# A Perceiver block on 8 cores: the weight splits leave GpSimd, Wo and W2 become native 32-bit products

## Chip, cores and metric

One Trainium2 chip, 8 of its cores. Each of the four batches goes to two cores, which repeat its work up to the last product, and there each works out half of the columns. The cores share nothing while they run. The metric is the device time in microseconds of the slowest core, median of the runs.

## What is computed

```python
x, ctx = (4, 128, 512), (4, 2048, 256)          # float32
x = cross_attention(layernorm(x), ctx)          # 16 heads of 32
x = causal_attention(...)                       # 8 heads of 128, low-rank keys and values
for l in range(6):                              # local transformer
    q, k, v = split(x_shifted @ Wqkv[l])        # 512 x 3072, 16 heads of 64
    q, k = rotary(l2norm(q)), rotary(l2norm(k))
    x = x + softmax(q @ k.T, masked) @ v @ Wo[l]    # 1024 x 512
    xn = layernorm(x_shifted) * g[l] + b[l]
    a, gate = split(xn @ W1[l] + b1[l])         # 512 x 2730
    x = x + (a * gelu(gate)) @ W2[l] + b2[l]    # 1365 x 512
```

The products are wanted in float32 accuracy.

## The kernel before

The first 193 us are the two attentions (`two_attentions`), the rest six equal layers (`local_transformer`). A core holds 128 rows of x, one to a partition.

**Weights.** A layer's weights are 17 chunks, at most 128 x 4 x 512 (1 MB): six of Wqkv (0 to 5), two of Wo (6, 7), six of W1 (8 to 13: gate 0, value 0, gate 1, value 1, gate 2, value 2), three of W2 (14 to 16). Chunk c of the next layer is called c + 17 in the tables. Each chunk goes through a ring of 9 slots. SyncE issues the loads in order, and a load waits until the chunk 9 before it has been used (line 1226). The first seven chunks of layer 0 are loaded and split in the attentions before it. Behind chunk 5 of each layer SyncE also issues the biases and scales (`load_layer`, line 1249: three of 256 KB and one of 1365 KB, spread over the partitions).

**Split products.** A weight chunk is split in two: ScalarE rounds `raw` into `hi` (`split_hi`, L1173, two halves of a chunk), and VectorE or GpSimd write `raw - hi` over `raw` as `lo` (`split_lo`, L1179, four pieces of a chunk of 128 x 512). The stationary operand is split likewise, and a product is high*high, high*low and low*high: three one-pass matmuls (L1706, L1707, L1714). For Wo and W2 each chunk is multiplied in two halves of 256 columns (`unit_by_halves`).

**Order.** Each engine runs a list written out by hand: `ATTENTION_PE`, `ATTENTION_ACT`, `ATTENTION_DVE`, `ATTENTION_POOL` and the steps in `layer`. The entries ("split", place) look up in `SPLIT_HI`, `SPLIT_LO_DVE` and `SPLIT_LO_POOL` which pieces are split at that place. An instruction's wait holds up everything behind it on its engine; `split_hi` waits for the chunk to have landed. ScalarE's places are, in order: "start", "x" (behind the turned x), "rot0" (between `rows` 0 and `norms` 0), "rot1", "rot3", "v0", "exp01", "v1", "p1", "wo", then "ln" and "g0" ahead of the first Gelu, "h0" behind it, "g1" ahead of the second, "h1" behind it, "g2" ahead of the third, "h2", "down".

A layer: the chunks k0, q0, k1, q1 are multiplied, each followed by a copy and squares (`rows`, ScalarE), the norm (`norms`), rotary factors on VectorE and GpSimd and three Newton steps; the heads are turned by TensorE (L1771), scores (L1786), Exp, division, turn, values (L1807) and Wo. Then the layer norm (L1547 to L1576), turn (L1838), W1, Gelu, the product of the halves (L1601), turn (L1857), W2.

## Time and profile before

| | us |
|---|---|
| median of 3 runs | 740.29 |
| lowest, highest | 737.58, 749.5 |
| span of the profiled execution, slowest core | 729.7 |
| spans of the 8 cores | 725.0 to 729.7 |
| mean granted TensorE clock, by core | 0.920 to 0.932 |
| GpSimd's last split in the attentions ends, layers begin | 190.1, 193.0 |
| x turned at the start of layers 1 to 5 | 277.7, 369.7, 461.7, 553.6, 646.0 |

How to read it: the span is that of one execution, from its first to its last instruction, and the median has some 10.6 us around it. DVE is VectorE, ACT ScalarE, PE TensorE, PEld its weight loads, POOL GpSimd, SPq SyncE's DMA queue. L1179 is a line of the kernel. Landing is the time from a DMA's issue until its semaphore is told.

### The profile page before, as it was taken

Reading aid. Unit: us, or ns where it says so; the run is one execution under the profiler, and the core shown is the slowest. Engines: PE = TensorE matmul, PEld = TensorE weight load, DVE = VectorE, ACT = ScalarE, POOL = GpSimd, SP = SyncE. Lnnn points to the kernel's source line nnn. Section 1 sums busy time; section 2 is a strip of 40 time slices with the busy share of each in tenths; the row PEclk is TensorE's granted clock in tenths of the full one; section 3 lists DMA queues with packets and bytes.
Section 4 is the critical chain, followed back from the end, with each engine's and each line's share of the span. In section 5 each row is a group of like instructions: output and inputs, shape, how many; then the busy total and the mean of one; then the engine's idle time right before and its main releaser. Section 6 shows DMA issues by size and latency. Waiting matters only on the chain. (4 is left out here: it accounts for less than half of the span.)

```text
span 729.7 us, 10208 instructions; the slowest of 8 cores (725.0 to 729.7 us)
## 1 busy us (share of the span) xinstructions
PE 586.2 (80%) x3559; PEld 463.2 (63%) x3559; DVE 561.4 (77%) x868; ACT 423.9 (58%) x882; POOL 442.8 (61%) x335
## 2 busy tenths in 40 slices
PE   7998969997887878688786877868778777787778
PEld 4886746655676676565765757657576565665557
DVE  3657857837496897959979599795998968989686
ACT  3234857855258663586635857358573585635752
POOL 0000000026547994879948799587995779957786
PEclk9999989998999998999989999898999899988999
DMA  7337899751198599724997358981588725897110
GB/s 207 97 77 148 193 283 242 257 176 57 38 284 294 148 283 280 251 86 139 267 294 235 110 162 253 287 279 57 165 265 253 259 78 170 265 284 247 34 44 7
DMA packets 73255, 137.83 MB, mean 189 GB/s; under 512 B 7491, under 2 KB 20845, under 8 KB 70998
## 3 DMA queue, kind: packets, MB, share of 16 engines
q1 hardware_dynamic: 73206, 137.19, 63.4%
q8 instruction: 29, 0.48, 0.3%
q14 instruction: 20, 0.16, 0.1%
HBM read 123.68 MB, written 0.13 MB: 170 GB/s over the span
## 5 line engine op out<-in xcount | busy, mean ns | idle before, releaser
L1179 POOL TENSOR_TENSOR ring_raw_as<-ring_raw,ring_hi 128x512 fp32r<-128x512 f32 (+2 forms) x249 | 349.5, 1439 | 68.5 <-ACT ring_hi L1173 68.5
L1173 ACT CAST ring_hi<-ring_raw 128x1024 fp32r<-128x1024 f32 (+2 forms) x184 | 174.0, 998 | 0.3
L1179 DVE TENSOR_TENSOR ring_raw_as<-ring_raw,ring_hi 128x512 fp32r<-128x512 f32 (+3 forms) x125 | 159.1, 1316 | 1.3 <-ACT ring_hi L1173 1.3
L1706 PE MATMUL proj<-ring_hi,xt 128*128 128x512 f32 (+1 forms) x288 | 123.3, 429 | 3.1 <-issue 1.4
L1707 PE MATMUL proj<-ring_raw_as,xt 128*128 128x512 f32 (+1 forms) x288 | 117.9, 410 | 0.0
L295 POOL TENSOR_TENSOR ring_raw_as<-ring_raw,ring_hi 128x1024 fp32r<-128x1024 f32 x9 | 23.9, 2688 | 138.1 <-ACT ring_hi L461 138.1
L1714 PE MATMUL proj<-ring_hi,xt 128*128 128x512 f32 (+1 forms) x288 | 78.8, 393 | 0.0
L1706 PEld LDWEIGHTS proj<-ring_hi,xt 128*128 128x128 f32 x288 | 59.7, 207 | 18.7 <-issue 5.7
L1707 PEld LDWEIGHTS proj<-ring_raw_as,xt 128*128 128x128 f32 x288 | 60.1, 209 | 10.2
L1714 PEld LDWEIGHTS proj<-ring_hi,xt 128*128 128x128 f32 x288 | 55.5, 199 | 10.2
L604 DVE TENSOR_REDUCE chunkmax<-score_a 128x1 f32<-128x512 f32 x64 | 43.4, 686 | 18.1 <-PE score_a L778 18.1
L1278 ACT CAST xt<-turnb 128x256 fp32r<-128x256 f32 x24 | 8.9, 373 | 76.4 <-PE turnb L1724 34.1
L484 ACT ACTIVATE prob_a<-score_a,rowmax_a 128x512 f32<-128x512 f32 x64 | 43.7, 692 | 12.2 <-DVE rowmax_a L608 12.2
L1326 ACT ACTIVATE prob<-score,negmax 128x128 f32<-128x128 f32 x96 | 34.2, 375 | 26.1 <-DVE negmax L1517 26.1
L1405 POOL TENSOR_TENSOR turned_half<-straight,cur_tab 128x512 f32<-128x512 f32 x24 | 37.5, 1566 | 12.6 <-ACT straight L1295 12.4
L1771 PE MATMUL turnb<-ident,qkv_rows 128*128 128x128 f32 x96 | 16.1, 321 | 33.0 <-DVE qkv_rows L1196 33.0
L812 PE MATMUL turn_a<-ident,prob_a 128*128 128x128 f32 x256 | 42.0, 289 | 0.8 <-DVE probT_a L627 0.4
L1786 PE MATMUL score<-kD,qT 128*128 128x256 f32 x96 | 32.1, 467 | 7.1 <-ACT kD L1316 7.1
L812 PEld LDWEIGHTS turn_a<-ident,prob_a 128*128 128x128 f32 x256 | 30.5, 145 | 10.5 <-issue 6.9
L1771 PEld LDWEIGHTS turnb<-ident,qkv_rows 128*128 128x128 f32 x96 | 12.6, 162 | 37.8 <-DVE qkv_rows L1196 37.6
L1857 PE MATMUL turnb<-ident,prob 128*128 128x128 f32 (+1 forms) x66 | 12.3, 312 | 25.2 <-DVE prob L1601 24.8
L1786 PEld LDWEIGHTS score<-kD,qT 128*128 128x128 f32 x96 | 22.7, 244 | 15.0 <-issue 10.9
(240 smaller groups left out, 1331.3 us busy)
## 6 DMA issues: line engine op xcount, KB each, us to landing
ring_raw<-in_L_ffn_Wqkv_dram SPq DMA_DIRECT2D x36, 1024.0 KB, 7.6
ring_raw<-in_L_ffn_W_dram SPq DMA_DIRECT2D x34, 1024.0 KB, 13.1
ring_raw<-in_L_ffn_Wo_dram SPq DMA_DIRECT2D x12, 1024.0 KB, 17.5
ring_raw<-in_L_ffn_W_dram SPq DMA_DIRECT2D x12, 684.0 KB, 7.2
b1B<-in_L_ffn_b_dram SPq DMA_DIRECT2D x6, 1365.0 KB, 14.2
ring_raw_as<-ring_hi SPq DMA_DIRECT2D x16, 256.0 KB, 7.3
ring_hi<-ring_hi SPq DMA_DIRECT2D x14, 256.0 KB, 11.6
ring_raw<-in_L_ffn_W_dram SPq DMA_DIRECT2D x5, 512.0 KB
```

The costliest lines, as they stand in the source:

```text
L484: nc.scalar.activation(prob[:, h % 2, 512 * c:512 * c + 512], score_bank(h, c), ACT.Exp, bias=rowmax[:, h % 2:h % 2 + 1], accum_out=sums[: ...
L604: nc.vector.tensor_reduce(chunkmax[:, h % 2, c:c + 1], score_bank(h, c), AX.X, ALU.max).then_inc(chunkmax_ready, 1)
L812: ins = nc.tensor.transpose(turnb[:, c % 2, t * P:(t + 1) * P], prob[:, h % 2, at:at + P], ident[:])
L1173: ins = nc.scalar.copy(hi[g % RING][:, ts, 0:n], raw[g % RING][:, ts, 0:n])
L1179: ops.tensor_tensor(piece(lo, g, t), piece(raw, g, t), piece(hi, g, t).bitcast(F32), ALU.subtract).then_inc(done.sem, 1)
L1326: ins = nc.scalar.activation(prob[:, a, h], score[:, h], ACT.Exp, bias=negmax[:, a, h:h + 1], accum_out=psums[:, a, h:h + 1])
L1405: nc.gpsimd.tensor_tensor(turned_half[:, r % 2].rearrange("p (h d) -> p h d", h=HALF), straight[:, r % 2].rearrange("p (h d) -> p h d", h= ...
L1706: nc.tensor.matmul(dst, high(t)[r], hi[g % RING][r, t, cols], start=first and t == 0, stop=False)
L1707: nc.tensor.matmul(dst, high(t)[r], lo[g % RING][r, t, cols], start=False, stop=False)
L1714: ins = nc.tensor.matmul(dst, low(t)[r], hi[g % RING][r, t, cols], start=False, stop=last and t == count - 1)
L1771: ins = nc.tensor.transpose(dst[:, h * P:(h + 1) * P], rows[:, a, h * P:(h + 1) * P], ident[:])
L1786: ins = nc.tensor.matmul(score[:, 2 * h:2 * h + 2].rearrange("p h t -> p (h t)"), qT[:, h], kD[:, h].rearrange("p e t -> p (e t)"), start= ...
```

## The change

- Only VectorE subtracts: `SPLIT_LO` takes the place of the two tables, with one semaphore. GpSimd keeps the sines, the scaling of keys, the tables and a bias.
- Wo and W2 are not split. `whole_products` multiplies the raw chunk with the unsplit operand in native 32-bit form, in the same two halves. `mixT` and `hidT` are kept once, by ScalarE (`m1b` by VectorE), instead of as high and low parts.
- The chunks 6, 7, 14, 15, 16 are gone from the tables, and the places of all other pieces are chosen anew. Chunk 8 (gate 0) moves from "exp1" to "rot0"; chunk 17 (the next layer's k0) from "h1" to "ln"; chunk 18 to "g0" and "h0"; chunk 20 from "down" and the next layer's "start" to "h1".
- In the attentions before, chunk 6 is no longer split ahead.
- In `ATTENTION_DVE` some steps change places (`newton3` 3, `rotate` 3 and `scale` 1 stand ahead of `max` 0, 1).

```diff
-POOL_AHEAD = ((1, 0), (0, 1), (0, 0), (6, 0), (6, 1), (2, 1), (4, 0), (3, 0), (4, 1))
-
-
-DVE_PIECES = {0: (2, 3), 1: (2, 3), 2: (1, 2, 3), 3: (1, 2, 3), 4: (1, 2, 3), 5: (), 6: (), 7: (), 8: (), 9: (2, 3),
-    10: (1, 2, 3), 11: (2, 3), 12: (3,), 13: (), 14: (), 15: (3,), 16: (2,)}
-SPLIT_HI = {"start": [(3, 1)], "x": [(4, 0), (4, 1)], "rot0": [(5, 0)], "rot3": [(5, 1)], "exp0": [(6, 0), (6, 1)],
-    "v1": [(7, 0), (7, 1)], "exp1": [(8, 0), (8, 1), (9, 0)], "p1": [(9, 1)], "wo": [(10, 0), (10, 1), (11, 0)],
-    "ln": [(11, 1), (12, 0), (12, 1), (13, 0)], "g0": [(13, 1)], "h0": [(14, 0), (14, 1), (15, 0)], "g1": [(15, 1)],
-    "h1": [(16, 0), (16, 1), (17, 0), (17, 1), (18, 0)], "g2": [(18, 1)], "h2": [(19, 0), (19, 1)], "down": [(20,
-    0)]}
-SPLIT_LO_DVE = {"start": [(3, 2)], "x": [(3, 3), (4, 1), (4, 2), (4, 3)], "ln": [(9, 2), (9, 3), (10, 1), (10, 2),
-    (10, 3)], "g0": [(11, 2), (11, 3)], "h0": [(12, 3)], "h1": [(15, 3), (16, 2)], "g2": [(17, 2), (17, 3)], "h2":
-    [(18, 2), (18, 3), (19, 1)], "down": [(19, 2), (19, 3), (20, 1)]}
-SPLIT_LO_POOL = {"x": [(1, 1), (2, 0), (3, 0), (4, 0)], "rot1": [(5, 0)], "rot2": [(5, 1), (5, 2), (5, 3)],
-    "scores": [(6, 0), (6, 1), (6, 2), (6, 3), (7, 0), (7, 1), (7, 2), (7, 3), (8, 0), (8, 1), (8, 2), (8, 3), (9,
-    0), (9, 1), (10, 0), (11, 0), (11, 1)], "ffn": [(12, 0), (12, 1), (12, 2), (13, 0), (13, 1), (13, 2), (13, 3),
-    (14, 0), (14, 1), (14, 2), (14, 3), (15, 0), (15, 1), (15, 2), (16, 0), (16, 1), (17, 0), (17, 1), (18, 0)]}
+POOL_AHEAD = ((1, 0), (0, 1), (0, 0), (2, 1), (4, 0), (3, 0), (4, 1))
+
+
+SPLIT_HI = {"x": [(5, 0), (5, 1)], "rot0": [(8, 0)], "rot1": [(8, 1)], "rot3": [(9, 0)], "v0": [(9, 1)], "exp01": [(10, 0)],
+    "v1": [(10, 1)], "p1": [(11, 0), (11, 1)], "wo": [(12, 0), (12, 1), (13, 0)], "ln": [(13, 1), (17, 0), (17, 1)],
+    "g0": [(18, 0)], "h0": [(18, 1), (19, 0)], "g1": [(19, 1)], "h1": [(20, 0), (20, 1)], "g2": [(21, 0)], "h2": [(21, 1)]}
+SPLIT_LO = {"x": [(5, 0), (5, 1), (5, 2), (5, 3)], "turn1": [(8, 0)], "max0": [(8, 1)], "max1": [(8, 2), (8, 3), (9, 0)],
+    "div1": [(9, 1), (9, 2)], "p1": [(9, 3), (10, 0), (10, 1)], "wo": [(10, 2), (10, 3), (11, 0), (11, 1), (11, 2), (11, 3),
+    (12, 0), (12, 1)], "ln": [(12, 2), (12, 3), (13, 0), (13, 1), (13, 2)], "g0": [(13, 3), (17, 0), (17, 1)], "h0": [(17, 2),
+    (17, 3)], "g1": [(18, 0), (18, 1)], "h1": [(18, 2), (18, 3), (19, 0)], "g2": [(19, 1), (19, 2)], "h2": [(19, 3), (20, 0),
+    (20, 1), (20, 2)], "down": [(20, 3), (21, 0), (21, 1), (21, 2), (21, 3)]}
...
-ATTENTION_ACT = (("rows", 0), ("split", "rot0"), ("norms", 0), ("rows", 1), ("split", "rot1"), ("split", "rot2"),
-    ("norms", 1), ("split", "rot3"), ("rows", 2), ("split", "turn0"), ("rows", 3), ("split", "keys0"), ("norms", 2),
-    ("keys", 0), ("split", "v0"), ("split", "exp0"), ("norms", 3), ("values", 0), ("split", "exp01"), ("exp", 0, 0),
-    ("exp", 0, 1), ("split", "keys1"), ("values", 1), ("keys", 1), ("split", "v1"), ("exp", 1, 0), ("probs", 0),
-    ("exp", 1, 1), ("split", "exp10"), ("split", "p0"), ("split", "m00"), ("mix", 0, 0), ("split", "exp11"), ("mix",
-    0, 1), ("probs", 1), ("split", "exp1"), ("split", "p1"), ("split", "m10"), ("mix", 1, 0), ("mix", 1, 1),
-    ("split", "wo"))
-ATTENTION_DVE = (("sums", 0), ("halve", 0), ("straight", 0), ("newton1", 0), ("straight", 1), ("split", "rot0"),
+ATTENTION_ACT = (("rows", 0), ("split", "rot0"), ("norms", 0), ("rows", 1), ("split", "rot1"),
+    ("norms", 1), ("split", "rot3"), ("rows", 2), ("rows", 3), ("norms", 2),
+    ("keys", 0), ("split", "v0"), ("norms", 3), ("values", 0), ("split", "exp01"), ("exp", 0, 0),
+    ("exp", 0, 1), ("values", 1), ("keys", 1), ("split", "v1"), ("exp", 1, 0), ("probs", 0),
+    ("exp", 1, 1), ("mix", 0, 0), ("mix", 0, 1), ("probs", 1), ("split", "p1"), ("mix", 1, 0), ("split", "wo"))
+ATTENTION_DVE = (("sums", 0), ("halve", 0), ("straight", 0), ("newton1", 0), ("straight", 1),
     ("sums", 1), ("newton2", 0), ("halve", 1), ("rotate", 0), ("rotate", 1), ("newton1", 1), ("newton3", 0),
     ("newton2", 1), ("newton3", 1), ("scale", 0), ("sums", 2), ("halve", 2), ("queries", 0), ("straight", 2),
-    ("sums", 3), ("newton1", 2), ("rotate", 2), ("newton2", 2), ("halve", 3), ("straight", 3), ("split", "rot1"),
-    ("max", 0, 0), ("newton1", 3), ("newton3", 2), ("newton2", 3), ("negate", 0, 0), ("max", 0, 1), ("split",
-    "rot2"), ("split", "rot3"), ("split", "v0"), ("split", "max00"), ("split", "max01"), ("newton3", 3), ("rotate",
-    3), ("negate", 0, 1), ("scale", 1), ("queries", 1), ("split", "max0"), ("split", "div00"), ("split", "div0"),
-    ("invert", 0, 0), ("split", "max10"), ("divide", 0, 0), ("invert", 0, 1), ("split", "max11"), ("split", "max1"),
-    ("max", 1, 0), ("negate", 1, 0), ("divide", 0, 1), ("max", 1, 1), ("split", "div10"), ("invert", 1, 0),
-    ("negate", 1, 1), ("probs", 0), ("divide", 1, 0), ("invert", 1, 1), ("split", "m00"), ("split", "div11"),
-    ("divide", 1, 1), ("mix", 0, 0), ("mix", 0, 1), ("probs", 1), ("split", "div1"), ("split", "p1"), ("mix", 1, 0),
-    ("split", "m10"), ("split", "wo"), ("mix", 1, 1))
-ATTENTION_POOL = (("split", "x"), ("sines", 0), ("split", "rot0"), ("sines", 1), ("split", "rot1"), ("keys", 0),
-    ("sines", 2), ("split", "rot2"), ("sines", 3), ("split", "rot3"), ("keys", 1), ("split", "scores"))
+    ("sums", 3), ("newton1", 2), ("rotate", 2), ("newton2", 2), ("halve", 3), ("straight", 3),
+    ("max", 0, 0), ("newton1", 3), ("newton3", 2), ("newton2", 3), ("negate", 0, 0), ("newton3", 3), ("rotate", 3),
+    ("scale", 1), ("max", 0, 1), ("negate", 0, 1), ("split", "turn1"), ("queries", 1), ("split", "max0"),
+    ("invert", 0, 0), ("divide", 0, 0), ("invert", 0, 1), ("divide", 0, 1), ("max", 1, 0), ("negate", 1, 0),
+    ("max", 1, 1), ("negate", 1, 1), ("probs", 0), ("split", "max1"), ("invert", 1, 0), ("divide", 1, 0),
+    ("invert", 1, 1), ("divide", 1, 1), ("split", "div1"), ("probs", 1), ("split", "p1"), ("mix", 1, 1), ("split", "wo"))
+ATTENTION_POOL = (("sines", 0), ("sines", 1), ("keys", 0), ("sines", 2), ("sines", 3), ("keys", 1))
...
-    def low_pieces(by_dve, c):
-
-        return [t for t in range(npieces(c)) if (t in DVE_PIECES[c]) == by_dve]
-
-
-    pieces_done = {by_dve: np.cumsum([len(low_pieces(by_dve, g % NCH)) if g >= AHEAD else 0 for g in range(DEPTH * NCH)])
-                   for by_dve in (True, False)}
+    def in_two_parts(g):
+        return CHUNKS[g % NCH][0] in ("qkv", "gate", "value")
+
+
+    parted = np.cumsum([in_two_parts(g) if g >= AHEAD else 0 for g in range(DEPTH * NCH)])
 
     def halves_done(g, half):
-        return 2 * (g - AHEAD) + half + 1
+        return 2 * (int(parted[g]) - 1) + half + 1
+
+    def pieces_done(g):
+        return 4 * int(parted[g])
 
     def split_hi(act, g, half):
 
-        c = g % NCH
         if half == 0:
             act.wait_ge(slot_loaded[g % RING], landed(g))
-        if rows_of(c, 2 * half) < P:
-            ins = nc.scalar.copy(piece(hi, g, 2), piece(raw, g, 2))
-        else:
-            ts, n = slice(2 * half, 2 * half + 2), width(g)
-            ins = nc.scalar.copy(hi[g % RING][:, ts, 0:n], raw[g % RING][:, ts, 0:n])
-        ins.then_inc(hi_ready.sem, 1)
-
-    def split_lo(eng, ops, g, t, done):
-
-        eng.wait_ge(hi_ready.sem, halves_done(g, t // 2))
-        ops.tensor_tensor(piece(lo, g, t), piece(raw, g, t), piece(hi, g, t).bitcast(F32), ALU.subtract).then_inc(done.sem, 1)
+        ts, n = slice(2 * half, 2 * half + 2), width(g)
+        nc.scalar.copy(hi[g % RING][:, ts, 0:n], raw[g % RING][:, ts, 0:n]).then_inc(hi_ready.sem, 1)
+
+    def split_lo(dve, g, t):
+
+        dve.wait_ge(hi_ready.sem, halves_done(g, t // 2))
+        nc.vector.tensor_tensor(piece(lo, g, t), piece(raw, g, t), piece(hi, g, t).bitcast(F32), ALU.subtract
+                                ).then_inc(lo_ready.sem, 1)
...
-            def hidden_high(j):
+            def keep_hidden(j):
                 ts = SPAN_TILES[j]
                 full = [t for t in ts if t < FT - 1]
                 src = bank(f"h{j}").rearrange("p (k t) -> p k t", k=4)
                 act.wait_ge(turned.sem, turned.at(l, turn_no[f"h{j}"] + 1))
-                ins = nc.scalar.copy(hid_hi[:, ts[0]:ts[0] + len(full)], src[:, 0:len(full)])
+                ins = nc.scalar.copy(hidT[:, ts[0]:ts[0] + len(full)], src[:, 0:len(full)])
                 if len(full) < len(ts):
-                    ins = nc.scalar.copy(hid_hi[0:FTAIL, FT - 1], src[0:FTAIL, len(full)])
-                ins.then_inc(hidhi_ready.sem, 1)
+                    ins = nc.scalar.copy(hidT[0:FTAIL, FT - 1], src[0:FTAIL, len(full)])
+                ins.then_inc(turn_read_act.sem, 1)
...
-            def mix_low(a, g):
-                dve.wait_ge(mixhi_ready.sem, mixhi_ready.at(l, 2 * a + g + 1))
+            def keep_mix(a, g):
+                name = f"m{a}{'ab'[g]}"
+                dve.wait_ge(turned.sem, turned.at(l, turn_no[name] + 1))
                 ks = slice(4 * a + 2 * g, 4 * a + 2 * g + 2)
-                src = bank(f"m{a}{'ab'[g]}")[:, 0:256].rearrange("p (h t) -> p h t", h=2)
-                low(mixT_lo[:, ks], src, mixT_hi[:, ks]).then_inc(turn_read_dve.sem, 1)
+                src = bank(name)[:, 0:256].rearrange("p (h t) -> p h t", h=2)
+                nc.vector.tensor_copy(mixT[:, ks], src).then_inc(turn_read_dve.sem, 1)
...
-            if pieces_done[False][g]:
-                pe.wait_ge(lo_pool.sem, int(pieces_done[False][g]))
-            if pieces_done[True][g]:
-                pe.wait_ge(lo_dve.sem, int(pieces_done[True][g]))
             if g >= AHEAD:
-                pe.wait_ge(hi_ready.sem, halves_done(g, 1))
+                pe.wait_ge(lo_ready.sem, pieces_done(g))
+
+        def whole_products(dst, cols, rows, g, ready, first, last, between):
+
+            pe.wait_ge(slot_loaded[g % RING], landed(g))
+            count = npieces(g % NCH)
+            for t in range(count):
+                r = slice(0, rows_of(g % NCH, t))
+                if t % 2 == 0:
+                    ready(t // 2)
+                if t == count - 1:
+                    between()
+                ins = nc.tensor.matmul(dst, rows(t)[r], raw[g % RING][r, t, cols], start=first and t == 0, stop=last and t == count - 1)
+            return ins
...
-            def unit_by_halves(name, c, high, low, high_ready, low_ready, first, last, halves, between=lambda: None):
+            def unit_by_halves(name, c, rows, ready, first, last, halves, between=lambda: None):
 
                 if first:
                     bank_free(l, name)
                 for n, half in enumerate(halves):
                     dst = (out_of(name), side_bank)[half][:, 0:256]
-                    ins = products(dst, slice(256 * half, 256 * half + 256), high, low, l * NCH + c, high_ready, low_ready, first, last,
-                                   between=between if n else lambda: None)
+                    ins = whole_products(dst, slice(256 * half, 256 * half + 256), rows, l * NCH + c, ready, first, last,
+                                         between if n else lambda: None)
```

## Rows read from the trace of the kernel before

**Rows 1.** The page's first part: engine, busy us, share of the span, instructions.

```profile
PE 586.2 (80%) x3559; PEld 463.2 (63%) x3559; DVE 561.4 (77%) x868; ACT 423.9 (58%) x882; POOL 442.8 (61%) x335
```

**Rows 2.** The page's costliest groups: busy us, mean ns, idle us before, releaser.

```profile
L1179 POOL TENSOR_TENSOR ring_raw_as<-ring_raw,ring_hi 128x512 fp32r<-128x512 f32 (+2 forms) x249 | 349.5, 1439 | 68.5 <-ACT ring_hi L1173 68.5
L1173 ACT CAST ring_hi<-ring_raw 128x1024 fp32r<-128x1024 f32 (+2 forms) x184 | 174.0, 998 | 0.3
L1179 DVE TENSOR_TENSOR ring_raw_as<-ring_raw,ring_hi 128x512 fp32r<-128x512 f32 (+3 forms) x125 | 159.1, 1316 | 1.3 <-ACT ring_hi L1173 1.3
```

**Rows 3.** The view of tile ring_raw: count, ns min/median/max, first and last start.

```profile
L1179 DVE TENSOR_TENSOR ring_raw_as<-ring_raw,ring_hi x125: 677/1410/1829, 242.7 to 720.0; 128x512 fp32r<-128x512 f32 x112, 128x342 fp32r<-128x342 f32 x6, 85x512 fp32r<-85x512 f32 x5, 128x256 fp32r<-128x256 f32 x1
```

**Rows 4.** Timeline of VectorE in layer 3's norm: start us, us, instruction.

```profile
515.02 1.18 DVE L1570 SCALAR_TENSOR_TENSOR rstd<-step_tmp,rstd 128x1 f32<-128x1 f32 x1
```

**Rows 5.** Busy us by stage: stretch, length, PE, PEld, DVE, ACT, POOL, clock, DMA.

```profile
193.00:236.30 43.30, 36.59 (x213) 29.93 (x214) 28.22 (x64) 27.09 (x71) 24.23 (x22) 0.96 0.84 258
...
461.70:511.40 49.70, 40.86 (x215) 33.09 (x215) 36.32 (x68) 32.80 (x77) 34.00 (x25) 0.87 0.60 200
511.40:517.90 6.50, 3.65 (x19) 1.57 (x17) 5.50 (x12) 0.97 (x4) 6.50 (x9) 1.00 0.34 114
517.90:553.60 35.70, 26.20 (x147) 22.89 (x147) 33.99 (x34) 22.62 (x29) 33.70 (x23) 0.95 0.79 234
```

**Rows 6.** Timeline of TensorE: second scores' mask and products; W2 product by halves.

```profile
444.10 0.29 PE L1706 MATMUL proj<-ring_hi,hid_hi 128*128 128x256 f32 x1
...
445.53 0.28 PE L1706 MATMUL score<-ring_hi,hid_hi 128*128 128x256 f32 x1
...
483.92 1.03 PE L1786 MATMUL score<-kD,qT 128*128 128x256 f32 x4
484.78 0.38 PE L1780 MATMUL score<-mask,ident 128*128 128x512 bf16 x1
```

**Rows 7.** Timeline of TensorE: ends of units, turns of heads and hidden rows.

```profile
203.44 1.07 PE L1714 MATMUL proj<-ring_hi,xt 128*128 128x512 f32 x4
206.16 1.07 PE L1714 MATMUL proj<-ring_hi,xt 128*128 128x512 f32 x4
209.45 1.09 PE L1771 MATMUL turnb<-ident,qkv_rows 128*128 128x128 f32 x8 [2.22 <-DVE qkv_rows L1196]
...
451.25 0.87 PE L1857 MATMUL turnb<-ident,prob 128*128 128x128 f32 x3 [4.12 <-DVE prob L1601]
...
479.99 1.09 PE L1771 MATMUL turnb<-ident,qkv_rows 128*128 128x128 f32 x8 [3.07 <-DVE qkv_rows L1196]
```

**Rows 8.** The view of source line 1230 from 246 to 247 us: issue, landing.

```profile
L1230 SPq DMA_DIRECT2D ring_raw<-in_L_ffn_Wqkv_dram x1: 383/383/383, 246.6 to 246.6; - x1
...
DMA to landing us min/median/max: 6.2/6.2/6.2
```

**Rows 9.** The view of source line 1238 from 203 to 203.5 us: issue, landing.

```profile
L1238 SPq DMA_DIRECT2D ring_raw<-in_L_ffn_W_dram x1: 743/743/743, 203.1 to 203.1; - x1
...
DMA to landing us min/median/max: 16.0/16.0/16.0
```

**Rows 10.** Issues by time, each followed by its row of the DMA view (KB, landing).

```profile
266.77 0.43 SPq L1254 DMA_DIRECT2D b1B<-in_L_ffn_b_dram  x1
...
b1B<-in_L_ffn_b_dram SPq DMA_DIRECT2D x1, 1365.0 KB, 16.2
...
284.65 0.37 SPq L1238 DMA_DIRECT2D ring_raw<-in_L_ffn_W_dram  x1
...
ring_raw<-in_L_ffn_W_dram SPq DMA_DIRECT2D x1, 1024.0 KB, 13.2
...
474.23 0.37 SPq L1238 DMA_DIRECT2D ring_raw<-in_L_ffn_W_dram  x1
...
ring_raw<-in_L_ffn_W_dram SPq DMA_DIRECT2D x1, 1024.0 KB, 10.4
```

**Rows 11.** Timeline of ScalarE in layer 3: the squares of k0's rows.

```profile
469.35 0.60 ACT L1297 ACTIVATE prob<-proj 128x512 f32<-128x512 f32 x1
```

79 lines of the change are left out of this document (26 added, 53 removed).

## Prediction

> **What bounds the kernel now.** I read the views from the outside in. The page's first part [rows 1] shows no engine full: TensorE 80%, VectorE 77%, GpSimd 61%. The costliest groups [rows 2] are the halves of the weight split. ScalarE's rounding (L1173) waited 0.3 us in 184 instructions: every chunk had landed long before it was asked for. GpSimd's subtraction idled 68.5 us behind ScalarE. The same subtraction on VectorE took 1316 ns in the mean, but 677 ns at best [rows 3]. So VectorE is held for half the time of such an instruction; even a 128x1 multiplication takes 1.18 us beside GpSimd [rows 4]. The table by stage of a middle layer [rows 5] has 49.7 us of attention, 6.5 of norm and 35.7 of feed-forward, 92 in all. In the feed-forward VectorE is busy 33.99 of 35.7 us, TensorE 26.20. VectorE bounds that stage, beside GpSimd's 33.70. In attention no engine is full: it is a chain between engines.
>
> The Trainium skill says in SBUF — State Buffer, section "SBUF: two separate sides", that VectorE with two SBUF inputs and a GpSimd instruction hold one port pair as an exclusive lock. The trace agrees (677 against 1316 ns). Its consequence, that freeing the pair is worth all the excess, is rival 1 below.
>
> **What is removed.** GpSimd loses 44 subtractions per layer, TensorE one of three products for Wo and W2, ScalarE 10 of 34 halves. VectorE gets 48 pieces instead of 23. At the uncontended 0.60 to 0.68 us (0.42 for the 342 wide), 48 pieces are some 28 us per layer against 23 at 1.32 = 30 us now: no dearer, and its other two-input instructions get faster too. In the feed-forward stage: 20 pieces at 0.6, 6 at 0.42, 5 us for bias and product, 2 for the rest, so 21 us of 35.7. VectorE stops bounding it.
>
> **Native products.** The scores are native: four instructions of 256 columns (two products) start 0.86 us apart as a group, so 0.43 us a product [rows 6]. Three split products of 256 columns take a quarter of 1.43 us = 0.36 [rows 6]. Wo and W2 have 19 pieces in two halves, 38 x 0.07 = 2.7 us more TensorE per layer. The part of it that lies on the path is inside the stages below. Bounds: 0 if a wait hides it all, 2.7 at 2.4 GHz, 5.4 at 1.2 GHz.
>
> **The order of the splits is what costs.** ScalarE is in order, and `split_hi` waits for its chunk's landing. A load of chunk c is issued when chunk c-9 is used up. Now the splits run far behind the loads. In the new lists they run at the loads' heels:
>
> Feed-forward, layers 0 to 4. ("ln", 17) stands ahead of the first Gelu, and so does ("g0", 18). Chunk 17 can only be asked for when g0 (chunk 8) is done, 3.0 us after the stage's start (a product unit takes 2.72 us, [rows 7]). A lone 1 MB lands 6.2 us after its issue [rows 8], at 9.2. Chunk 18 follows it some 4 us later, at 13.3 (a queued megabyte takes 3.4 to 3.7 us, below). Split 1.0, table load and Gelu 1.9, product and semaphores 0.8: the first hidden rows are ready at 17.0. TensorE finishes g1 at 8.3 and then stands 8.7 us ahead of the turn, where before it waited 1. After 4.12 us of idleness three turns took 0.87 us where eight take 1.09 after 3.07 us [rows 7], so it comes back at 1.2 GHz for a while (the stages' granted clock, 0.87 to 0.95 [rows 5], shows such stretches); I add 2 us. h1 is done at 22.4. Its end releases chunk 20, which ("h1", 20) wants ahead of the last Gelu: landing 28.6, two halves and one kept tile to 31.1, then chunk 21 ("g2") landing 32.7, Gelu and product to 34.8. Turn, four pieces in two halves (3.4, or 4.8 with the slow start) and the first half of the last chunk (1.3): the next layer's rows are added at 42.0 against 35.7. **+6.3 us a layer, +31.5 for five.** Bounds: +3.5 if both landings come 1 us earlier and the clock stays up, +9 with later landings and a cold engine. Layer 5 has nothing to split in advance; VectorE's relief and the native products cancel, 0 (within -2 and +1).
>
> Attention. ("rot0", 8) stands between the first rows and their norm. Call L the landing of chunk 8. In layer 0 it is issued at 203.1 and takes 16.0 us [rows 9], so L = 219.1; the split is not ready for ScalarE before that, while the norm ran at 201. From L: split 1.0, norm 0.5, rows of q0 1.1, second half 1.0, norm 0.5, Newton steps and scaling 1.1: the heads are turned at L + 5.2 = 224.3 instead of 209.45 [rows 7]. Then v0, scores, v1 (8.8 us), keys' columns and second scores (4.2), and maxima, Exp, division and turns to the first output product (6.4 after the first scores). At the end VectorE has eight pieces ("wo", 4.4 us) ahead of the addition on which the shifted rows wait: 2.2 us. The stage ends at L + 34.9 = 254.0 against 236.3. **+17.7 us in layer 0.**
>
> In layers 1 to 5 the same load is queued behind the biases and Wo. In layer 1 the bias lands at 266.77 + 16.2 = 283.0 and the fourth megabyte after it at 284.65 + 13.2 = 297.9 [rows 10]: 3.73 us each, so chunk 8 at 294.2, 16.5 us after the layer's start at 277.7. In layer 3 the third megabyte after it lands at 474.23 + 10.4 = 484.6 [rows 10]; at 3.73 us each chunk 8 is there at 473.4, 11.7 after 461.7. ScalarE comes to that place about 8.3 us after the start (rows of k0 end at 469.95, [rows 11]), so it stands still 3 to 8 us. I take L = 15: the stage takes 49.9 us against 49.7, the stall eating what the freed VectorE wins behind it; with a colder clock **+0.5 a layer, +2.5**. Bounds: L = 11.7 gives -3.1 each, L = 17 and a cold TensorE +3.5.
>
> The norm between the stages has GpSimd's subtractions beside it (6.50 of 6.5 us busy, [rows 5]). Alone, its chain needs about 4.5 to 5: **-1.5 us, six times, -9** (bounds 0 and -2). Before the layers two GpSimd pieces of a split fall away, but TensorE's last products set that end: -0.5 (bounds 0 and -2).
>
> **Sum.** 31.5 + 17.7 + 2.5 - 9 - 0.5 = +42 us. On the profiled execution's 729.7 us span that is 772; what lies around it (740.29 - 729.7 = 10.6 against the median) makes it 782.
>
> The DMA page of the Trainium skill (DMA: Bandwidth & Descriptors, "Rules for kernel authors") says to issue early and wait on the semaphore late. This change moves the waits early, and no row of before has such a wait, so that rule points the same way as the list above. Its effect is the two stalls; it adds no further term.
>
> **Rivals.**
> 1. The relief decides (faster). If landings hide after all, attention is 45 us, the norm 5, the feed-forward is TensorE's 25.4: 16.5 us less in four layers, about 15 in the others, 740 - 80 = 660. For it: VectorE's 33.99 of 35.7. Against it: chunk 17 cannot be issued before g0 is done, in any order. It would need a megabyte to land in 2 us. 4%. It is the side to which the lock rule of the SBUF page leads.
> 2. The stalls are half as dear. It decides when chunk 8 lands under 10 us after a layer's start, and chunk 18 under 10 us after the stage's: attention -5 and feed-forward +1 in four layers, -5.5 each with the norm; +12 in layer 0, 0 to +3 elsewhere: about 733 to 750. 12%.
> 3. Worse: a cold TensorE in every restart (h1, the native products at 1.2 GHz are 0.86 us each), later landings since the loads, too, are asked for later. FFN +9, attention +3.5: 45 + 18 (layers 1 to 5) + 18 (layer 0) + 1 - 3 (norm at -0.5 each) = +79, about 820. 14%.
> 4. The new place does not hold ScalarE up, because its casts could go past a wait. In order, they cannot; 1%.
> The forecast, 782 us within its own bounds (+20 to +65): 69%.
>
> **Chances and range.** From 733 (rival 2's low end) upwards, the lower tenth ends at about 753 and the upper tenth at about 812. This kernel's measurement tells 2% apart. Below 725: rival 1 and a little of 2, 5%. Within 2% (725 to 755): most of 2, 9%. Slower: 86%.
>
> **What would show it.** ScalarE's L1173, idle 0.3 us before, should wait for DMA 20 us in layer 0 and 3 to 8 us in the others at "rot0", and some 8 us twice in each feed-forward of layers 0 to 4. TensorE's turns (L1857) should wait over 8 us per layer. GpSimd busy below 100 us; VectorE's split mean near 650 ns. The feed-forward stage should last 42 us, the norm 5. The prediction is wrong if chunk 8's and 17's waits are absent, or if those waits are there and TensorE does not stand for them.

## The result and the profile after

The changed kernel takes 828.35 us (median of 5 runs, 826.05 to 844.06) against 740.29: a ratio of 1.125, 95% interval 1.117 to 1.133. Slower, as forecast, but by 88 us and not 42, and above the range of 753 to 812. The profiled execution has a span of 824.2 us on its slowest core (799.5 on its fastest), 94.5 more than before. In some executions of every kernel here, two or more cores are granted a lower clock for a while and the time is some per cent longer; the ratios leave out executions that this made clearly longer.

From the page of the kernel after: its first part answers to [rows 1], its groups to [rows 2] (busy us, mean ns, idle us before, releaser):

```profile
PE 618.7 (75%) x3342; PEld 475.5 (58%) x3342; DVE 498.4 (60%) x965; ACT 369.9 (45%) x816; POOL 89.2 (11%) x84
...
L1153 ACT CAST ring_hi<-ring_raw 128x1024 fp32r<-128x1024 f32 (+1 forms) x132 | 127.3, 993 | 173.3 <-DMA ring_raw<-in_L_ffn_Wqkv_dram 96.2
L1158 DVE TENSOR_TENSOR ring_raw_as<-ring_raw,ring_hi 128x512 fp32r<-128x512 f32 (+1 forms) x264 | 163.5, 676 | 28.3 <-ACT ring_hi L1153 28.3
...
L1737 PE MATMUL turnb<-ident,qkv_rows 128*128 128x128 f32 x96 | 18.2, 353 | 84.1 <-DVE qkv_rows L1176 84.1
...
L1824 PE MATMUL turnb<-ident,prob 128*128 128x128 f32 (+1 forms) x66 | 14.0, 345 | 53.6 <-DVE prob L1572 53.6
```

Every engine is less busy than before, by share, and the kernel is slower: that is the picture of a new wait. ScalarE's rounding (L1153, L1173 before) waited 0.3 us in the whole kernel before; now it waits 173.3. The turns of the heads (L1737) and of the hidden rows (L1824) stand behind it. VectorE's subtraction fell from 1316 to 676 ns: the relief came, and bought nothing.

The view of ScalarE's waits says what it stood for (us in total, times, longest us):

```profile
ACT ring_hi L1153 <- DMA ring_raw<-in_L_ffn_Wqkv_dram: 96.2, 20, 9.8
ACT ring_hi L1153 <- DMA ring_raw<-in_L_ffn_W_dram: 76.8, 6, 17.8
```

Twenty waits for chunks of the next layer's Wqkv, in the feed-forwards of layers 0 to 4; six waits, one a layer, for W1's first chunk, chunk 8. The table by stage, to lay beside [rows 5] (layer 0's attention; layer 3's attention, norm and feed-forward, this last one from the first turn of the norm to the next layer's rows):

```profile
186.20:253.50 67.30, 40.42 (x196) 31.71 (x197) 36.06 (x79) 27.71 (x72) 11.85 (x15) 0.82 0.55 167
513.50:575.20 61.70, 40.85 (x200) 31.95 (x199) 39.65 (x82) 29.42 (x74) 9.97 (x10) 0.84 0.58 180
575.20:579.70 4.50, 3.32 (x13) 1.22 (x12) 4.13 (x11) 0.50 (x2) 1.26 (x1) 0.81 0.47 153
579.70:624.70 45.00, 34.32 (x130) 28.35 (x131) 21.51 (x39) 16.97 (x22) 0.00 (x0) 0.72 0.63 184
```

By layers, from the turns of x, on the slowest core of each (core 2 before, core 4 after): the work before the layers took 186.2 instead of 193.0 us (-6.8), layer 0 108.9 instead of 84.6 (+24.3), layers 1 to 4 110.2, 108.2, 111.2 and 110.2 instead of some 92 (+71.5 together), layer 5 89.3 instead of 83.7 (+5.6). In layers 1 to 4 the attention stage ends 61.8 us after the layer's start (mean of 64.7, 60.4, 61.7, 60.4) where it ended after 49.9: +11.9 each. Norm and feed-forward together take 48.1 instead of 42.2: +5.9.

The slowest core is not the average one. Read in the same way from the traces of all eight cores, and averaged:

| us, mean of 8 cores | before | after | more | forecast |
|---|---|---|---|---|
| ahead of the layers | 189.8 | 187.2 | -2.6 | -0.5 |
| attention, layer 0 | 43.6 | 67.9 | +24.4 | +17.7 |
| norm and feed-forward, layer 0 | 41.1 | 46.0 | +4.8 | +4.8 |
| attention, each of layers 1 to 4 | 50.1 | 59.6 | +9.5 | +0.5 |
| norm and feed-forward, each of layers 1 to 4 | 42.0 | 46.3 | +4.3 | +4.8 |
| attention, layer 5 | 50.2 | 57.3 | +7.1 | +0.5 |
| the rest of layer 5 | 33.5 | 31.0 | -2.5 | -1.5 |

The feed-forward came out as forecast; the attention did not, in any layer.

The chain of work that ended last, in layer 3's attention, in order of time (start us, us, what):

```profile
514.33 17.73 DMA ring_raw<-in_L_ffn_W_dram
...
532.08 0.03 ACT ring_hi L1153
...
537.65 1.06 DVE rnorm L1476
...
538.80 1.66 DVE qkv_rows L1176
...
540.50 1.97 PE turnb L1737 x8
```

A load of W1, issued 0.8 us after the layer's start at 513.5, sets the first turn of the heads at 540.5.

### The profile page after: what moved, and what is told of

Same layout as the page of the kernel before. It is cut to its first block, busy times and chain, and to the rows that moved or that the text cites. A ratio compares the mean times of both kernels' runs of the same rounds, so it can differ in the third digit from the quotient of the medians.

```text
span 824.2 us, 9437 instructions; the slowest of 8 cores (799.5 to 824.2 us)
## 1 busy us (share of the span) xinstructions
PE 618.7 (75%) x3342; PEld 475.5 (58%) x3342; DVE 498.4 (60%) x965; ACT 369.9 (45%) x816; POOL 89.2 (11%) x84
## 4 chain that ended last, share of the span: by engine, by line
PE 30%; DMA 21%; DVE 16%; ACT 6%; issue 3%; SPq 0%; POOL 0%; DVEq 0%; POOLq 0%
DMA ring_raw<-in_L_ffn_W_dram 12%; DMA ring_raw<-in_L_ffn_Wqkv_dram 8%; PE proj L1659 5%; DVE ring_raw_as L1158 5%; PE proj L1672 5%; PE proj L1673 4%; PE proj L1680 4%; PE score L1659 4%; PE score L1752 3%; DVE qkv_rows L1176 2%; PE turnb L1737 1%; ACT ring_hi L1153 1%; PE turnb L1824 1%; DVE rowmax L1482 1%; ACT prob L1305 1%
## 5 line engine op out<-in xcount | busy, mean ns | idle before, releaser
L1153 ACT CAST ring_hi<-ring_raw 128x1024 fp32r<-128x1024 f32 (+1 forms) x132 | 127.3, 993 | 173.3 <-DMA ring_raw<-in_L_ffn_Wqkv_dram 96.2
L1158 DVE TENSOR_TENSOR ring_raw_as<-ring_raw,ring_hi 128x512 fp32r<-128x512 f32 (+1 forms) x264 | 163.5, 676 | 28.3 <-ACT ring_hi L1153 28.3
L1672 PE MATMUL proj<-ring_hi,xt 128*128 128x512 f32 (+1 forms) x288 | 125.7, 437 | 2.0 <-ACT xt L1258 1.5
L1737 PE MATMUL turnb<-ident,qkv_rows 128*128 128x128 f32 x96 | 18.2, 353 | 84.1 <-DVE qkv_rows L1176 84.1
L1680 PE MATMUL proj<-ring_hi,xt 128*128 128x512 f32 (+1 forms) x288 | 79.8, 398 | 0.0
L1672 PEld LDWEIGHTS proj<-ring_hi,xt 128*128 128x128 f32 x288 | 62.0, 215 | 18.7 <-issue 4.7
L1673 PEld LDWEIGHTS proj<-ring_raw_as,xt 128*128 128x128 f32 x288 | 61.8, 215 | 10.6
L1737 PEld LDWEIGHTS turnb<-ident,qkv_rows 128*128 128x128 f32 x96 | 15.1, 183 | 87.6 <-DVE qkv_rows L1176 87.1
L1680 PEld LDWEIGHTS proj<-ring_hi,xt 128*128 128x128 f32 x288 | 56.9, 204 | 10.5
L1824 PE MATMUL turnb<-ident,prob 128*128 128x128 f32 (+1 forms) x66 | 14.0, 345 | 53.6 <-DVE prob L1572 53.6
L478 ACT ACTIVATE prob_a<-score_a,rowmax_a 128x512 f32<-128x512 f32 x64 | 43.7, 693 | 12.1 <-DVE rowmax_a L602 12.1
L1468 DVE TENSOR_TENSOR step_tmp<-rnorm 128x8 f32<-128x8 f32 x24 | 3.8, 158 | 69.0 <-ACT rnorm L1285 69.0
L1824 PEld LDWEIGHTS turnb<-ident,prob 128*128 128x128 f32 (+1 forms) x66 | 9.7, 178 | 58.1 <-issue 57.7
L806 PE MATMUL turn_a<-ident,prob_a 128*128 128x128 f32 x256 | 42.2, 290 | 0.8 <-DVE probT_a L621 0.4
L1572 DVE TENSOR_TENSOR prob<-straight 128x512 f32<-128x512 f32 (+1 forms) x18 | 11.4, 634 | 48.6 <-ACT straight L1331 47.9
L1558 DVE TENSOR_TENSOR straight<-proj,b1B 128x512 f32<-128x512 f32 (+1 forms) x36 | 22.6, 629 | 25.6 <-PE proj L1680 25.6
L1659 PE MATMUL proj<-ring_raw,hidT 128*128 128x256 f32 (+1 forms) x132 | 37.0, 430 | 0.0
```

Source lines behind the costliest of these rows:

```text
L478: nc.scalar.activation(prob[:, h % 2, 512 * c:512 * c + 512], score_bank(h, c), ACT.Exp, bias=rowmax[:, h % 2:h % 2 + 1], accum_out=sums[: ...
L806: ins = nc.tensor.transpose(turnb[:, c % 2, t * P:(t + 1) * P], prob[:, h % 2, at:at + P], ident[:])
L1153: nc.scalar.copy(hi[g % RING][:, ts, 0:n], raw[g % RING][:, ts, 0:n]).then_inc(hi_ready.sem, 1)
L1158: nc.vector.tensor_tensor(piece(lo, g, t), piece(raw, g, t), piece(hi, g, t).bitcast(F32), ALU.subtract).then_inc(lo_ready.sem, 1)
L1659: ins = nc.tensor.matmul(dst, rows(t)[r], raw[g % RING][r, t, cols], start=first and t == 0, stop=last and t == count - 1)
L1672: nc.tensor.matmul(dst, high(t)[r], hi[g % RING][r, t, cols], start=first and t == 0, stop=False)
```

## Experiments

The theory: ScalarE, in order, waits for loads at places where TensorE's next turn hangs on it ("rot0" in attention, "ln" and "h1" in the feed-forward), and that is the whole loss. The rivals: native products, low clock behind the stalls, VectorE's longer list, the order of the loads in itself. Where a result has no ratio, the medians of its own comparison on one chip are given.

**Both stages' waits away, one at a time and together.** The tables are written anew; the change of products and of engines stays. The table edits are shown shortened, and `SPLIT_LO` follows `SPLIT_HI`. Attention alone:

```diff
-SPLIT_HI: "rot0": (8,0); "rot1": (8,1); "rot3": (9,0); "v0": (9,1); "exp01": (10,0); "v1": (10,1); "p1": (11,0-1); "wo": (12,0) to (13,0)
+SPLIT_HI: "exp01": (8,0); "v1": (8,1), (9,0); "p1": (9,1); "wo": (10,0) to (11,0); "ln": (11,1) to (17,1)
```

> The changed kernel with chunks 8 to 12 split later in the attention (chunk 8 ahead of the first Exp instead of ahead of the first norm, 9 to 12 behind it), the feed-forward's first-taken splits left where they are. Theory A: the wait before the norm is gone, the attention's 60 us become 47 to 50; 6 x 11 = 66 us less, plus 5 more in layer 0, about 760 us, with the waits of the feed-forward left. Theory B: VectorE has as many pieces as before, they only bunch towards the norm; 828 us or more.

764.5 us (759.5 to 773.4), ratio 1.034 (1.027 to 1.042). In its profile the first heads are turned 15 to 16 us after the layer's start (25 to 28 in layers 1 to 4 of the changed kernel) and the stage ends at 48 to 51; the feed-forward still takes 42 to 46. With its waits gone from the six attention stages the kernel is 64 us faster.

The feed-forward alone:

```diff
-SPLIT_HI: "x": (5,0-1); "ln": (13,1), (17,0-1); "g0": (18,0); "h0": (18,1), (19,0); "g1": (19,1); "h1": (20,0-1); "g2": (21,0); "h2": (21,1)
+SPLIT_HI: "x": (4,0) to (5,1); "ln": (13,1); "h1": (17,0-1); "g2": (18,0-1); "h2": (19,0-1); "down": (20,0-1)
```

> The changed kernel with the next layer's chunks split later (chunk 17 behind the second Gelu instead of ahead of the first, 18 and 19 behind that, 20 at the end, 21 and 22 in the next layer), the attention's order left. Theory A: the feed-forward's turns come 7 and 8 us earlier, 43 us become 31 (native products and DMA's own pace included), 5 x 10 = 50 us less, but the biases and Wo are queued as before, so the wait for chunk 8 grows by some of it: 780 to 800 us. Theory B: 828 us.

789.0 us (781.9 to 793.5), ratio 1.070 (1.061 to 1.078). The waits for Wqkv are gone and the feed-forward takes 26.1 us, but the wait for chunk 8 has grown, as was expected (ScalarE's waits):

```profile
ACT ring_hi L1147 <- DMA ring_raw<-in_L_ffn_W_dram: 93.3, 6, 18.8
```

93.3 us against 76.8, and attention now ends 66 to 69 us after the start of layers 1 to 5. A faster feed-forward brings the next layer's start nearer to the load that it waits for. So each repair alone returns less than both: 64 + 39 = 103 us.

Both, with chunk 5 moved to "rot0" and "rot1" and chunks 12 and 13 to "ln" and "g0": the change as it stands, with hardly a wait left in its lists:

> Both of the two orders before together. Theory A: no wait for a landing is left on ScalarE's way to the norm or to a Gelu, and what VectorE gains from GpSimd's silence shows: attention 48, norm 4.6, feed-forward 30 us, 83 a layer against 92 in the kernel before, so about 690 us. Theory B: 828 us. Between them: if the native products or VectorE's 48 pieces cost more than the relief brings, 740 us or more.

**698.5 us** (695.4 to 710.9), ratio 0.947 (0.939 to 0.955): 130 us less than the changed kernel and 5% faster than the kernel before. Its page's first part, its view of lines, and layer 2 as a whole, from the second turn of the heads to the end of attention, and its feed-forward:

```profile
PE 600.7 (87%) x3342; PEld 467.0 (67%) x3342; DVE 503.9 (73%) x965; ACT 368.2 (53%) x816; POOL 89.6 (13%) x84
```

```profile
L1147 ACT CAST ring_hi<-ring_raw 128x1024 fp32r<-128x1024 f32 (+1 forms) x132 | 124.7, 996 | 1.8 <-DMA ring_raw<-in_L_ffn_Wqkv_dram 1.0 <-DMA ring_raw<-in_L_ffn_W_dram 0.6
```

```profile
363.00:444.30 81.30, 68.79 (x340) 54.86 (x340) 66.03 (x130) 46.56 (x98) 11.22 (x11) 0.96 0.76 229
391.60:412.10 20.50, 15.14 (x101) 12.35 (x101) 14.85 (x30) 13.67 (x38) 0.98 (x4) 1.00 0.64 201
416.60:444.30 27.70, 27.51 (x129) 23.37 (x130) 21.19 (x39) 17.92 (x24) 0.00 (x0) 0.94 0.72 219
```

The rounding waits 1.8 us instead of 173.3. TensorE is busy 27.5 of 27.7 us: the feed-forward is bound by TensorE, where VectorE was busy 33.99 of 35.7 before [rows 5]. The same products, the same 264 subtractions on VectorE alone: only the places differ. The place between rows and norm does little harm by itself: here it holds chunk 5, which landed long before, and the first turn comes 17.7 us after the start in layers 2 to 5, 15.9 to 16.1 in the kernel with attention alone changed, where nothing stands there.

**The landing itself.** In the changed kernel, `load_layer` (biases and scales, 2.1 MB) goes behind the next four chunks' loads (6 to 9), so that chunk 8 is asked for with less ahead of it:

```diff
-                if c == C_WO:
+                if c == 10:
                     load_layer(l)
```

> The changed kernel, with one thing moved: the loads of the biases and scales (2.1 MB) are issued behind those of Wo and of the first two W1 chunks instead of ahead of them. No split moves, no engine gets more or less work. Theory A (ScalarE's wait for the landing of chunk 8 holds the attention): in the changed kernel it stands 10 to 18 us there in each layer; 2.1 MB at 3.5 us a megabyte less in front of it let the chunk land some 7 us sooner, so 6 x 7 = 42 us less, 785 us, and the wait at that place falls by as much. Theory B (VectorE, with 48 pieces a layer, or the native products set the pace): nothing changes, 828 us.

800.2 us (780.4 to 817.0), beside 737.6 for the kernel before. In four of these five executions at least two cores had a mean granted clock of 0.77 to 0.85. The one without such cores took 780.4 us, 46 less than such an execution of the changed kernel (827.1, no core below 0.876), where 43 were expected. On core 2 of the profiled execution, whose clock was 0.91, chunk 8 is waited for 1.8 to 3.7 us in layers 1 to 5 and the first turn comes at 16 to 18, as thought; but the list then meets chunk 9 or 10 at "exp01", ahead of the first Exp, and waits 2.5 to 5.2 us there. The wait moves to the next place that is too early.

The same edit in the kernel without waits is the control:

> Both stages' splits later, and the layer's biases and scales also issued behind the next two chunks instead of ahead of them. In the changed kernel that move alone was worth about 28 us, by my theory only because a chunk's landing was waited for. With the splits later no chunk is waited for, so it should be worth nothing: 698 +- 5. The rival, that the transfers' order costs in itself (by what they do to TensorE or to the queue), gives some 15 to 25 us less: 675 to 685.

703.8 us (691.5 to 715.2), ratio 0.938 (0.927 to 0.949): the same as without it. The order of the loads is worth something only where a landing is waited for.

**The place.** Chunk 8's halves behind the two norms instead of between them:

```diff
-ATTENTION_ACT = (("rows", 0), ("split", "rot0"), ("norms", 0), ("rows", 1), ("split", "rot1"), ("norms", 1), ("split", "rot3"),
+ATTENTION_ACT = (("rows", 0), ("norms", 0), ("rows", 1), ("norms", 1), ("split", "rot0"), ("split", "rot1"), ("split", "rot3"),
```

> The changed kernel with chunk 8's two rounding halves moved in ScalarE's list from between the first rows and norms to right behind the two norms; the feed-forward and all else as changed. The first turn no longer waits for chunk 8 and comes at +16 after the layer's start (now +25 to +28). But rows 2 and 3 still stand behind the three halves, at L + 3.1 instead of L + 5.3, so the second turn of the heads comes only 2 to 6 us earlier. Theory: 3 to 6 us a layer, 793 to 808. Rival A (the place between rows and norm is the whole loss, as the prediction had it): 8 to 11 us a layer, 762 to 780. Rival B (the landing sets the end wherever the split stands): 820 to 828.

798.6 us (787.8 to 801.7), ratio 1.071 (1.047 to 1.096), inside the theory's 793 to 808. The first turn comes at 14.9 to 15.2 in layers 1 to 5, but rows 2 and 3 stand behind the splits now, so the second comes at 26 to 33 in layers 1 to 4, where it came at 37 to 39. Neither rival fits: the step costs what stands behind the wait, not a fixed price. (The interval, 775 to 811 us, reaches rival A's upper end; the second turn is what speaks against it.)

**Native products.** In both kernels, the changed one and the one without waits, the first piece's product is issued twice, ten products of 256 columns more in a layer:

```diff
+                if t == 0:
+                    nc.tensor.matmul(dst, rows(t)[r], raw[g % RING][r, t, cols], start=first, stop=False)
```

> The changed kernel with the first piece of every native product of Wo and W2 issued twice: ten more products of 128x128 by 256 columns in a layer (that piece's contribution is counted twice in the output). It prices the native products where they stand. My theory, that the loss is in ScalarE's waits for landings and that the native products cost 0.43 us each at 2.4 GHz, gives at most 4.3 us a layer; those of W2's first chunk lie under the wait for the last Gelu, those of Wo mostly on the path: 1 to 3 us a layer, so 828 + 6 to 18 = 834 to 846. The rival, that native products are what makes the changed kernel slow (cold TensorE at 0.86 us each, all of them on the path), gives 8 us or more a layer: 875 or more.

833.8 us (833.3 to 844.2), ratio 1.131 (1.118 to 1.143), 5.5 more than the changed kernel, at the low end of the 6 to 18 expected. The native products are not what makes it slow.

> The same ten more native products a layer (first piece counted twice) in the kernel whose splits all stand later (both stages ordered anew, 698.5 us). There no wait for a landing hides any of them. Theory: 2 to 4.3 us a layer, 698 + 12 to 26 = 710 to 724. Rival (native products are hidden anyway): 698 to 703.

744.8 us (733.9 to 748.1), beside 738.7 for the kernel before and 46 more than without them, where 12 to 26 were expected. Its layer 3 on core 2, in the table by stage, to lay beside the 81.3 us above:

```profile
456.80:542.50 85.70, 73.59 (x361) 59.08 (x360) 66.10 (x130) 46.55 (x98) 11.23 (x11) 0.94 0.74 222
```

85.7 - 81.3 = 4.4 us for ten products, so the price of 0.43 each is right where the clock stays up. Two cores of the same execution, and one feed-forward on the slower:

```profile
core 2: 713.9 us, clock 0.909
...
core 4: 742.9 us, clock 0.841
```

```profile
532.80:567.60 34.80, 34.64 (x141) 29.33 (x142) 21.28 (x39) 17.70 (x24) 0.00 (x0) 0.78 0.74 236
```

TensorE is busy 34.64 of 34.8 us at 0.78, where core 2 takes 28.6: where it is the bound, the stage is as long as its clock is low. Core 2, with the same mean clock as the slowest core without the added products (0.909), is 713.9 - 693.6 = 20 us longer, inside the expected 12 to 26. The rest of the 46 us is not shown to be the products' doing. The slowest core was at 0.81 long before its first added product. The same 20 us on cores 4 and 6 of one die, in the attentions ahead of the layers, where nothing was added:

```profile
20.00:40.00 20.00, 20.00 (x91) 17.17 (x90) 9.85 (x14) 4.35 (x6) 1.82 (x3) 0.81 0.28 77
20.00:40.00 20.00, 20.00 (x115) 17.39 (x114) 10.35 (x16) 4.36 (x6) 1.82 (x3) 1.00 0.24 71
```

Core 4 begins its layers at 202.1 us, core 2 at 189.7.

**GpSimd's silence.** In the kernel without waits GpSimd takes back the first two pieces of chunks 10 to 13 and of the next layer's 0 to 2:

```diff
+SPLIT_LO_POOL: "scores": (10,0-1), (11,0-1); "ffn": (12,0-1), (13,0-1), (17,0-1), (18,0-1), (19,0-1)
+                    pe.wait_ge(lo_pool.sem, int(by_pool[g]))
```

> Both stages' splits later, but GpSimd takes 14 of the 48 low pieces of a layer again (chunks 10 to 13 and the next layer's 0 to 2, the first two pieces of each). It tells what an idle GpSimd is worth. If its two-input instructions hold VectorE as before (677 against 1316 ns), VectorE loses as much as it gives up, the chains of its small instructions in the norm and in the feed-forward are longer, and the time is 705 to 735. The rival, that only the order matters and VectorE at 73% busy is glad of the help, gives 685 to 698.

709.2 us (703.9 to 717.6), ratio 0.956 (0.944 to 0.969), at the lower end of the theory's range, and its interval overlaps that of 0.947 (0.939 to 0.955). One layer's three stages on core 1:

```profile
434.50:483.60 49.10, 38.23 (x199) 30.19 (x199) 39.27 (x80) 28.23 (x72) 11.36 (x9) 0.97 0.87 237
483.60:487.20 3.60, 2.77 (x13) 1.10 (x12) 3.32 (x11) 0.50 (x2) 3.60 (x7) 1.00 0.43 155
487.20:516.50 29.30, 27.53 (x130) 23.34 (x131) 20.53 (x27) 17.74 (x24) 12.79 (x11) 0.94 0.73 237
```

The feed-forward loses 1.6 us (29.3 against 27.7), the norm gains 0.9. VectorE has 12 instructions fewer in that stage and is busy 20.53 us instead of 21.19: what it hands over it pays back, as [rows 3] would have it. The Trainium skill says the same of the two engines in SBUF — State Buffer, section "SBUF: two separate sides" (the shared port pair is a lock and no split of the bandwidth); the trace agrees with these 20.53 us. But with neither engine as the bound it is worth next to nothing.

**Low clock.** The changed kernel with products for nothing while TensorE waits, 34 ahead of the first turn of the heads, 22 and 10 ahead of the second and third hidden turns:

```diff
+                if a == 0:
+                    keep_clock(turn_bank(l, "q0"), 34)
...
+                if j and l + 1 < DEPTH:
+                    keep_clock(dst, (0, 22, 10)[j])
```

> The changed kernel with products for nothing on TensorE while it waits: 34 of 128x512 bf16 (0.28 us each at full clock, 9.4 us) ahead of the first turn of the heads in each layer, 22 and 10 ahead of the turns of the second and third hidden rows in layers 0 to 4. It tells how much of the loss is the low clock after the stalls: in the changed kernel the granted clock is at 0.5 for some 180 us behind the first layer's start, before for some 95. If the low clock behind the stall lengthens the path (turn to output end 34.5 us instead of 29.7, feed-forward at 0.72), the time falls by 20 to 40 us, to 788 to 808. If ScalarE's waits and VectorE's chain alone set it, the time stays at 828, within 8.

842.2 us (840.8 to 849.5), ratio 1.137 (1.119 to 1.156): no gain, and neither expectation. A timeline of TensorE on core 0 tells part of why:

```profile
446.25 7.51 PE L1641 MATMUL turnb<-mask,ident 128*128 128x512 bf16 x34
456.32 1.09 PE L1739 MATMUL turnb<-ident,qkv_rows 128*128 128x128 f32 x8 [2.56 <-DVE qkv_rows L1176]
...
521.30 4.92 PE L1641 MATMUL turnb<-mask,ident 128*128 128x512 bf16 x22
526.06 0.60 PE L1828 MATMUL turnb<-ident,prob 128*128 128x128 f32 x4
```

Ahead of the heads they fill a wait and harm nothing. Those at 521.3 I had put at the wrong turn: the long waits stand ahead of the first and the third hidden turn, and here 22 products were simply in the way (on this core the second turn comes 12 to 13 us after the first, 7 to 8 in the changed kernel). The attention stage can still be read. The 34 products took 7.51 us, not the 9.4 expected, and ended 2.6 us ahead of the turn; on most cores the clock fell all the same, and the part from the first turn to the second took 10 to 12 us. On core 1 it stayed up in four layers; this is layer 1, from the first turn to the second and from there to the end of the stage:

```profile
325.40:334.00 8.60, 8.60 (x44) 7.00 (x43) 7.34 (x20) 6.27 (x17) 2.26 (x4) 1.00 0.72 191
334.00:358.30 24.30, 17.19 (x102) 13.26 (x101) 18.94 (x38) 12.96 (x38) 0.78 (x3) 0.93 0.31 90
```

8.6 us at full clock where the changed kernel took 10.3 at 0.82, and 24.3 against 24.4 (its rows stand below). So the low clock right behind the turn is worth 1.7 us a layer, not the 5 that the stage is too long. What all the low clock of the changed kernel costs, the feed-forward's too, this run doesn't tell. With ten such products in the kernel without waits nothing was gained at all:

> The kernel with both stages' splits later (698.5 us), with 10 such products (2.8 us) ahead of the first turn of the heads, where TensorE waits 3 to 4 us. Low clock matters: 3 to 4 us of each layer at 0.5 give back 1 to 2 us, so 6 to 12 us less, 687 to 693. Otherwise 698.

705.2 us (699.7 to 714.5), ratio 0.950 (0.937 to 0.963), beside 698.5 and 0.947 without them.

**VectorE's list.** The changed kernel's attention from the first turn to the second, and to the end, in layer 3; then the same of the kernel before:

```profile
540.50:550.80 10.30, 10.30 (x42) 8.48 (x43) 8.03 (x21) 6.17 (x17) 2.93 (x4) 0.82 0.36 108
550.80:575.20 24.40, 17.84 (x102) 13.76 (x101) 19.02 (x38) 12.84 (x38) 0.86 (x4) 0.88 0.29 87
```

```profile
480.00:492.10 12.10, 8.81 (x43) 6.93 (x43) 11.96 (x22) 6.83 (x21) 10.17 (x8) 1.00 0.74 266
492.10:511.40 19.30, 16.82 (x116) 14.03 (x116) 9.98 (x21) 16.31 (x40) 14.31 (x12) 0.83 0.21 73
```

The second part grew from 19.3 to 24.4 us, and VectorE's work in it from 9.98 to 19.02. So its eight pieces of "wo" were moved behind the norm, where ScalarE waits for chunk 17 anyway:

```diff
-SPLIT_LO: "wo": (10,2) to (12,1); "ln": (12,2) to (13,2)
+SPLIT_LO: "ln": (10,2) to (13,2)
```

> The changed kernel with VectorE's eight low pieces that stand ahead of the addition of the attention's rows (place wo) moved behind the norm (place ln), where ScalarE waits for chunk 17 anyway. From the second turn of the heads to the end of the attention's output takes 22 to 25 us in the changed kernel, 18.9 before, and 20.5 in the kernel with both stages' splits later, which has eight pieces fewer there. If VectorE's pieces are what lengthens it: 20.5 again, 2 to 4 us a layer, 828 - 12 to 24 = 804 to 816, the waits for chunk 8 and 17 unchanged. If the native products or the clock lengthen it: 824 to 832.

818.4 us (815.9 to 829.1), beside 735.4 for the kernel before. The second part, in layer 3:

```profile
551.80:573.80 22.00, 16.73 (x101) 13.38 (x101) 14.57 (x30) 12.82 (x38) 0.86 (x4) 0.92 0.31 96
```

22.0 us instead of 24.4: about 2 us a layer belong to these pieces, and 10 us of the time, a little under the 12 to 24 expected. With about the same VectorE work and clock 1.00 the kernel without waits takes 20.5 there.

## Why the prediction missed

**Right.** The direction and the mechanism: the splits stand at the heels of the loads, ScalarE waits for landings, TensorE waits behind it. The signs it named are there: GpSimd busy 89.2 us (below 100), VectorE's subtraction at 676 ns (650), waits twice in each feed-forward of layers 0 to 4 (7 to 9.8 us for chunk 17, 7 to 8.9 for chunk 20; "some 8"), and the turns behind them. Norm and feed-forward of a middle layer should go from 42.2 to 47.0 us (42 + 5); they went to 48.1 on the slowest core and 46.3 in the mean of all. The native products cost 0.43 us each where nothing disturbs TensorE. Rival 1 lost as written, since the waits came.

**Luck.** Layer 0 should be 22.5 us longer and was 24.3 on the slowest core, but its parts were not right: the attention took 24.0 more (67.3 against 43.3) where 17.7 were forecast, norm and feed-forward 0.3 more where 4.8 were.

**The step that failed is the attention stage, that of layers 1 to 5 above all**, forecast at 49.9 us against 49.7, "+0.5 a layer, +2.5" in all, with +3.5 as its worst bound. On the slowest core it was +11.9 in each of layers 1 to 4 and +8.5 in layer 5, 56 us together where 2.5 were forecast; the whole miss is 94.5 - 42 = 52, and the other terms' errors about cancel. In the mean of the cores it was 45 us. The forecast had "the stall eating what the freed VectorE wins behind it". The stall came and the gain did not. The sum had three parts:

- **L, the landing of chunk 8: 15 predicted.** In the mean of the cores it was 16.0 in layers 1 to 4, so this part was sized about right. On the slowest core it was 16.9 to 19.5 (18.6 in layer 3), 3.6 too late there. ScalarE stood still 7.5 to 13.7 us and not 3 to 8, as it came to this place some 6 us after the layer's start and not 8.3. The issues of SyncE's queue in the changed kernel, then before:

```profile
500.34 0.51 SPq L1234 DMA_DIRECT2D b1B<-in_L_ffn_b_dram  x1
...
511.51 0.38 SPq L1213 DMA_DIRECT2D ring_raw<-in_L_ffn_Wo_dram  x1
514.33 4.69 SPq L1218 DMA_DIRECT2D ring_raw<-in_L_ffn_W_dram  x2
```

```profile
455.31 2.14 SPq L1233 DMA_DIRECT2D ring_raw<-in_L_ffn_Wo_dram  x2
463.01 0.37 SPq L1238 DMA_DIRECT2D ring_raw<-in_L_ffn_W_dram  x1
```

  Chunk 8 takes the slot of the previous layer's last chunk, so in both kernels it is asked for right behind the layer's start: 0.8 us after 513.5, and 1.3 us after 461.7 before. Wo's second chunk is asked for 2.0 us ahead of the start, before both stood some 6 us ahead, but the biases were issued earlier than before (13 us ahead, not 11) and landed only 18.9 us later, at 519.2, 5.7 us into the layer. The three megabytes behind them came at 4.3 us each, where the forecast had 3.73. So the queue was slower on this core; why, no run shows. The Trainium skill's DMA: Bandwidth & Descriptors, section "Rules for kernel authors", says to issue a transfer early and wait for it late; the trace agrees: waiting late alone (both stages' splits later) brought back 130 us.
- **From L to the turn: 5.2 predicted, 8.4 measured**, on nearly every core and layer. The sum had ScalarE's steps and 1.1 us of VectorE's. The timeline of VectorE and GpSimd in these microseconds, and VectorE's same two steps in the kernel before:

```profile
536.92 0.41 DVE L1463 TENSOR_TENSOR qkv_rows<-qkv_rows,turned_half 128x256 f32<-128x256 f32 x1
...
537.34 0.15 DVE L1476 SCALAR_TENSOR_TENSOR rnorm<-step_tmp,rnorm 128x8 f32<-128x8 f32 x1
...
537.63 1.04 POOL L1389 TENSOR_TENSOR qkv_rows<-qkv_rows,rnorm 128x512 f32<-128x512 f32 x1 [1.74 <-DVE rnorm L1476]
537.65 1.05 DVE L1476 SCALAR_TENSOR_TENSOR rnorm<-step_tmp,rnorm 128x8 f32<-128x8 f32 x1
538.63 2.94 POOL L1379 TENSOR_TENSOR turned_half<-straight,cur_tab 128x512 f32<-128x512 f32 x2
538.80 1.65 DVE L1176 TENSOR_TENSOR qkv_rows<-qkv_rows,rnorm 128x512 f32<-128x512 f32 x1
```

```profile
477.14 1.05 DVE L1506 SCALAR_TENSOR_TENSOR rnorm<-step_tmp,rnorm 128x8 f32<-128x8 f32 x1
478.29 1.64 DVE L1196 TENSOR_TENSOR qkv_rows<-qkv_rows,rnorm 128x512 f32<-128x512 f32 x1
```

  The rotation ends at 537.3, and only then come the Newton steps; the last one takes 1.05 us beside GpSimd's scaling of the keys, where the same instruction took 0.15 a moment earlier, and the scaling of the queries 1.65 beside the sines (0.69 at its shortest in this trace). A GpSimd with only 84 instructions left still had them on the path. The two steps took as long before, 1.05 and 1.64, and the change leaves the scaling and the sines on GpSimd: these 2.8 us could have been read before the result, where the forecast put 1.1. That GpSimd is the reason is read from the trace; no run took that overlap away.
- **From the turn to the end: 29.7 predicted, 34.7 measured.** The kernel before needs 12.1 + 19.3 = 31.4, so I had counted a gain of 1.7 from a freed VectorE. In fact VectorE had twice the work in the second part. Its "wo" pieces cost some 2 us (measured by moving them), the low clock 1.7 (read from the run with products for nothing), the native products of Wo 16 x 0.07 = 1.1 (an estimate from the two prices). These are about 5.

In the mean of the cores the stage of layers 1 to 4 took 59.6 us against the 49.9 of this sum: L is 1.0 of these 9.7 us, the way to the turn 3.2, the rest behind it.

The other terms: from the end of attention to the first turn of the norm it is 4.5 us instead of 5.5, so -1.0 and not -1.5. Before the layers -0.5 was forecast: it was -6.8 from one slowest core to the other, -2.6 in the mean, and I have not followed it up. Rival 2's terms (four layers at -5.5, +12, 0 to +3) add up to about 730, not to 733 to 750. Rival 3's 820 lies near the result, but for another reason: it had +9 in the feed-forward and +3.5 in attention, and the layers have it the other way round.

## What to carry over

A split, a cast or any step that waits for a transfer goes on an in-order engine where nothing urgent stands behind it, and what stands behind it is part of its price. In a ring, a load can't be asked for before the chunk in its slot has been used: chunk 8 hangs on the last product of the layer before, so no order of the splits has it asked for earlier. A later place in the list avoids the wait. A stall in one stage also hides part of the next one's, so two misplaced waits are worth more when both go (130 us) than one by one (103). When all engines' shares fall and the time rises, look for the one group whose idle time was nothing before.

## What was not expected of the hardware

The granted clock has a third level in these traces, 0.81, between 0.50 (1.2 GHz) and 1.00 (2.4 GHz). Added up from the clock records of the profiled executions, no core of the kernel before was at it, two cores of the changed kernel were for some 120 us each (4, the slowest, and 5), six cores of the kernel without waits for some 145 us each, and all eight with ten more products a layer, for 142 to 446 us. It comes to cores two at a time: 0 and 1, 2 and 3, 4 and 5, 6 and 7 had nearly the same share of it, while the next two of the same die were at 1.00, as in the rows of cores 4 and 6 above. It comes and goes between executions of one kernel: other executions of the kernel before had mean clocks of 0.77 to 0.85 on two to eight cores.

The Trainium skill names such a level, 13/16, in TensorE: Matmul & The Clock Gate, section "Seeing it yourself", as a peak-current limit that takes a whole die. The figure agrees with the 0.81. The rows differ on the die: two of its cores had the level and two did not. No run here shows its cause, nor that denser products bring it on. Two microseconds of it, on core 4 with ten more products, where TensorE was busy throughout:

```profile
542.40:544.40 2.00, 2.00 (x10) 1.65 (x9) 1.93 (x5) 0.00 (x0) 0.00 (x0) 0.81 0.96 317
```
